# Head 0 in one job of all query columns, with the dummy matmuls at the start placed anew

## The diff under test

Head 0 becomes one job of 8 blocks; its query row is spread in one go into two other PSUM banks, and its first score tile is filled in three pieces. Two of head 1's value products stay ahead of the scores, six go behind the third tile of head 0. Some PSUM slots change their banks, ScalarE copies the rest of the value weights later, and VectorE's splits come ahead of head 1's scores. Of the sixteen dummies ahead of the wait for `ln_shift` eleven stay; two are put ahead of the first `score_weights` and three ahead of the second.

```diff
-WARM_UP = (16, 2)
+WARM_UP = (11, 2)
...
-FIRST_PARTS = ((0, T // 2), (T // 2, T))
-JOBS = [(0, *part) for part in FIRST_PARTS] + [(h, 0, T) for h in range(1, H - 2)] + [(h, *part) for part in PARTS for h in (H - 2, H - 1)]
+JOBS = [(h, 0, T) for h in range(H - 2)] + [(h, *part) for part in PARTS for h in (H - 2, H - 1)]
...
-        r0_ps = [banks[:, 2, :], banks[:, 5, :]]
+        r0_ps = bank_pair(6)
...
-        rt_ps = banks[0:H * T, 3, 0:P]
-        w_rest_ps, bout_ps = [banks[:, 6, :], banks[:, 1, 0:2 * D]], slot_b[:, (H - 2) * D:(H - 1) * D]
+        rt_ps = banks[0:H * T, 5, 0:P]
+        w_rest_ps, bout_ps = [banks[:, 1, :], banks[:, 2, 0:2 * D]], slot_b[:, (H - 2) * D:(H - 1) * D]
...
+        def second_slot(t):
+            if t < EARLY_SECOND:
+                return banks[:, 2, (2 + t) * P:(3 + t) * P]
+            return banks[:, 3 + t // (T // 2), t % (T // 2) * P:(t % (T // 2) + 1) * P]
...
+        EARLY_SECOND = 2
...
             def second_values(*tiles):
                 for t in tiles:
-                    last = pe.matmul(block(slot_b, t), block(h0_t, t), w_val[:, 1, :], start=True, stop=True)
-                    if t % (T // 2) == T // 2 - 1:
+                    if t == EARLY_SECOND:
+                        pe.wait_ge(values_ready, values_done(0, T - 1))
+                    last = pe.matmul(second_slot(t), block(h0_t, t), w_val[:, 1, :], start=True, stop=True)
+                    if t in (EARLY_SECOND - 1, T - 1):
                         last.then_inc(z_ready, 1)
...
-            def spread_rows(i):
+            def spread_rows():
 
                 pe.wait_ge(r_col_ready, 1)
-                if i == 1:
-                    pe.wait_ge(values_ready, T)
-                for t in range(T // 2):
-                    column = r_col[:, 0, i * T // 2 + t:i * T // 2 + t + 1]
-                    last = pe.matmul(block(r0_ps[i], t), column.to_broadcast([P, P]), ident, start=True, stop=True)
-                last.then_inc(r0_product, 1)
+                for t in range(T):
+                    last = pe.matmul(block(r0_ps, t), r_col[:, 0, t:t + 1].to_broadcast([P, P]), ident, start=True, stop=True)
+                    if t % (T // 2) == T // 2 - 1:
+                        last.then_inc(r0_product, 1)
...
+            def keep_busy(n):
+                for _ in range(n):
+                    pe.matmul(banks[:, 1, 0:P], ones[:, :], ones[:, :], start=True, stop=True)
+
             pe.wait_ge(ident_ready, 1)
             turn_h0(0)
             turn_h0(1)
             pe.wait_ge(vecs_loaded[0], 16)
+            keep_busy(2)
             score_weights(0)
             turn_h0(2)
             first_value_weights()
             turn_h0(3)
+            keep_busy(3)
             score_weights(1)
             score_bias()
...
-            other_value_weights(5, H)
+            other_value_weights(5, 6)
             pe.wait_ge(k_max_ready, 1)
             pe.matmul(km_ps, k_max[:, :].to_broadcast([H, P]), ident[0:H, 0:H], start=True, stop=True).then_inc(k_max_spread, 1)
-            second_values(4, 5, 6, 7)
-            pe.wait_ge(w_rest_ready, 1)
-            second_values(0)
-            spread_rows(0)
-            second_values(1, 2, 3)
-            pe.wait_ge(w_rest_ready, 2)
+            other_value_weights(6, H)
+            second_values(*range(EARLY_SECOND))
+            spread_rows()
...
                     for i in range(end - first):
                         if j + t == 0 and i == 2:
+                            pe.wait_ge(first_cols_filled, 2)
+                        if j + t == 0 and i == 3:
+                            pe.wait_ge(w_rest_ready, 1)
+                        if j + t == 0 and i == 4:
                             pe.wait_ge(tile_filled, 1)
+                        if j + t == 0 and i == 6:
+                            pe.wait_ge(w_rest_ready, 2)
+                            pe.wait_ge(values_ready, 1 + EARLY_SECOND)
...
-                    attend(j, {4: [turn_query_rows, lambda: spread_rows(1)]} if j == 0 else {})
+                    attend(j, {2: [turn_query_rows], 3: [lambda: second_values(*range(EARLY_SECOND, T))]})
...
+            scale_values(0, range(1))
+            act.wait_ge(w_product, 2)
+            copy(w_rest[:, 0:4 * D], w_rest_ps[0]).then_inc(w_rest_ready, 1)
+            act.wait_ge(w_product, 3)
+            act.wait_ge(z_ready, 1)
+            copy(w_rest[:, 4 * D:], w_rest_ps[1]).then_inc(w_rest_ready, 1)
+            scale_values(1, range(EARLY_SECOND))
+            scale_values(0, range(1, T))
             store_query_rows()
-            scale_values(1)
             copy(h0_hi, h0_t[:, :]).then_inc(h0_hi_ready, 1)
+            act.wait_ge(w_rest_ready, 2)
+            copy(w_val_hi, w_rest).then_inc(w_val_hi_ready, 1)
+            scale_values(1, range(EARLY_SECOND, T))
...
-                    dve.wait_ge(pv_ready, 1)
-                if h == 0:
-                    dve.wait_ge(r0_product, j + 1)
+                    dve.wait_ge(p_ready, 1)
                 elif JOB_OF_HEAD[h] == j:
                     dve.wait_ge(r_loaded[h % R_ROWS], 16 * ((h - 1) // R_ROWS + 1))
                 for t in range(T):
@@ -1034,16 +1057,17 @@
                         dve.wait_ge(adj_loaded[t // 2], 16)
                     if T * j + t >= RING:
                         dve.wait_ge(tile_used, T * j + t + 1 - RING)
-                    rows = r0_ps[j] if h == 0 else r_row[h % R_ROWS][:, cols]
-                    spans = (cols,)
+                    scores, edges = ring[:, tile_slot(j, t), cols], adj_t[:, t, cols]
                     if j + t == 0:
-                        spans = (slice(0, QUARTER), slice(QUARTER, HALF))
-                    for span in spans:
-                        last = dve.scalar_tensor_tensor(out=ring[:, tile_slot(j, t), span],
-                                                        in0=rows[:, span.start - cols.start:span.stop - cols.start],
-                                                        scalar=p_col[:, t, h:h + 1], in1=adj_t[:, t, span], op0=ALU.max,
-                                                        op1=ALU.mult)
-                        last.then_inc(tile_filled if span.stop == cols.stop else first_cols_filled, 1)
+                        for a, b in ((0, QUARTER), (QUARTER, HALF), (HALF, N)):
+                            dve.wait_ge(r0_product, 1 if b <= HALF else 2)
+                            dve.scalar_tensor_tensor(out=scores[:, a:b], in0=r0_ps[:, a:b], scalar=p_col[:, t, h:h + 1],
+                                                     in1=edges[:, a:b], op0=ALU.max, op1=ALU.mult)\
+                               .then_inc(tile_filled if b == N else first_cols_filled, 1)
+                        continue
+                    rows = r0_ps if h == 0 else r_row[h % R_ROWS][:, cols]
+                    dve.scalar_tensor_tensor(out=scores, in0=rows, scalar=p_col[:, t, h:h + 1], in1=edges, op0=ALU.max,
+                                             op1=ALU.mult).then_inc(tile_filled, 1)
...
             score_tiles(0)
-            score_tiles(1)
             dve.wait_ge(h0_t_ready[0], 1)
             dve.wait_ge(h0_t_ready[1], 1)
             dve.wait_ge(h0_hi_ready, 1)
             dve.tensor_tensor(h0_lo, h0_t[:, :], h0_hi.bitcast(F32), ALU.subtract).then_inc(h0_split, 1)
-            add_head(0)
             dve.wait_ge(w_val_hi_ready, 1)
             dve.tensor_tensor(w_val_lo, w_rest, w_val_hi.bitcast(F32), ALU.subtract).then_inc(w_val_split, 1)
+            score_tiles(1)
             for j in range(len(JOBS)):
-                if j == 0:
-                    score_tiles(2)
-                elif j < 3:
+                if j < 2:
                     add_head(j)
                     score_tiles(j + 2)
```

More of the change, by code:

```diff
@@ L273, in build @@
         r0_product, w_rest_ready = sem("r0_product"), sem("w_rest_ready")
+        p_ready = sem("p_ready")
         r_loaded = [sem(f"r_loaded{i}") for i in range(R_ROWS)]
@@ L316, in tile_slot @@
         def tile_slot(j, t):
-            return (T * j + t) % RING
+            return (T * (j + 1) + t) % RING
         def token_columns(part):
@@ L331, in build @@
         DIST_AHEAD = len(EARLY_DIST_STEPS) + len(DIST_STEPS)
+        EARLY_SECOND = 2
         def values_done(h, t):
-            if h < 2:
-                return T * h + t + 1
+            if h == 0:
+                return t + 1 + (EARLY_SECOND if t else 0)
+            if h == 1:
+                return T + t + 1
             return T * 2 * (h // 2) + T * (t // (T // 2)) + 2 * (t % (T // 2)) + h % 2 + 1
@@ L747, in _ @@
             copy(w_kq.rearrange("p (i h) -> p h i", i=2), w_kq_ps[:, :, 0:2]).then_inc(w_kq_ready, 1)
[L749 to L752, removed]
             def query_columns(n, heads):
@@ L758, in query_columns, with scale_values @@
                 act.activation(r_col[:, heads, :], r_col[:, heads, :], ACT.Square, scale=HALF_C).then_inc(r_col_ready, 1)
-            query_columns(1, slice(0, 1))
```

(23 more changed lines are left out.)

## What the kernel has to compute

```python
h = max(layernorm(x), 0)
feat = (h @ fc_w + fc_b)                  # 8 heads of 128
q, k = feat @ q_w + q_b, feat @ k_w + k_b # one number per node and head
logits = leaky_relu(q + k.T + (1 - adj) * -1e9, 0.01)
out = softmax(logits) @ feat              # per head
x = x + sigmoid(out @ fp_w + fp_b + h)
# then a second layer (convolution, distance kernel, gated unit) on x
```

## Baseline

| what | before |
|---|---|
| time, median of 3 runs | 201.01 us (200.83 to 201.82) |
| span of the profiled execution, slowest core (core 6) | 199.5 us |
| spans of the eight cores | 198.5 to 199.5 us |
| TensorE busy | 193.5 us (97%) |
| VectorE busy | 171.3 us (86%) |
| ScalarE busy | 70.6 us (35%) |
| mean granted TensorE clock, by core | 0.995 to 1.000 |
| the two largest lines of the chain that ended last | score products L563 58%, convolution L611 9% |

### Its profile

How to read it: one execution, slowest core, us unless ns; L and a number is a source line. 1 busy time by engine, 2 the same in 40 slices (tenths; PEclk the granted TensorE clock), 3 DMA queues, 4 the chain that set the end, 5 groups by cost and what they waited for, 6 DMA issues and landing times.

```text
span 199.5 us, 3893 instructions; the slowest of 8 cores (198.5 to 199.5 us)
## 1 busy us (share of the span) xinstructions
PE 193.5 (97%) x1559; PEld 186.4 (93%) x1559; DVE 171.3 (86%) x343; ACT 70.6 (35%) x161; POOL 13.3 (7%) x23
## 2 busy tenths in 40 slices
PE   7899999999999999999999999999999999999992
PEld 7899899999999999999999999999999899887892
DVE  0936599999999999999999997867788799999585
ACT  2508290400400304140040040003755894963441
POOL 1150000400000000000000042001111000000000
PEclk9999999999999999999999999999999999999999
DMA  5999449404030120300400000000120011000003
GB/s 149 234 325 333 156 78 335 180 3 105 0 108 0 57 52 0 108 0 0 110 0 0 3 0 0 3 0 0 24 33 14 8 20 15 3 0 0 0 0 105
DMA packets 8304, 12.78 MB, mean 64 GB/s; under 512 B 5152, under 2 KB 5984, under 8 KB 7648
## 3 DMA queue, kind: packets, MB, share of 16 engines
q1 hardware_dynamic: 8064, 12.26, 20.9%
q10 hardware_dynamic: 224, 0.30, 0.4%
HBM read 11.47 MB, written 0.56 MB: 60 GB/s over the span
## 4 chain that ended last, share of the span: by engine, by line
PE 93%; DMA 4%; SPq 1%; issue 0%; DVE 0%; ACT 0%
PE banks L563 58%; PE banks L611 9%; PE banks L663 5%; PE banks L681 4%; DMA fc_t<-in_fc_t 4%; PE banks L725 2%; PE banks L652 2%; PE banks L474 1%; PE banks L475 1%; PE banks L476 1%; PE banks L455 1%; PE banks L461 1%; PE banks L486 1%; PE banks L588 1%; PE banks L581 1%; PE banks L449 1%
## 5 line engine op out<-in xcount | busy, mean ns | idle before, releaser
L563 PE MATMUL banks<-values,ring 128*128 128x129 f32 x1024 | 116.2, 275 | 0.1
L563 PEld LDWEIGHTS banks<-values,ring 128*128 128x128 f32 x1024 | 115.2, 192 | 0.3 <-issue 0.2
L1042 DVE SCALAR_TENSOR_TENSOR ring<-r_row,p_col,adj_t 128x1024 f32<-128x1024 f32 (+2 forms) x72 | 70.6, 1043 | 3.7 <-PE banks L563 3.5
L789 ACT ACTIVATE values<-banks,v_scale 128x128 f32<-128x128 f32 x48 | 13.0, 381 | 31.3 <-PE banks L476 31.3
L1065 DVE SCALAR_TENSOR_TENSOR y<-banks,rden,y 128x128 f32<-128x128 f32 x64 | 17.6, 343 | 0.4
L1042 DVE SCALAR_TENSOR_TENSOR ring<-banks,p_col,adj_t 128x512 f32<-128x512 f32 (+1 forms) x17 | 10.9, 712 | 2.7 <-DMA adj_t<-in_adj_t 2.2
L731 ACT ACTIVATE values<-v_col 128x8 f32<-128x8 f32 x8 | 1.4, 212 | 32.7 <-PE banks L476 32.1
L1166 DVE TENSOR_TENSOR ring<-ring,adj_t 128x1024 f32<-128x1024 f32 x8 | 9.8, 1220 | 0.5 <-ACT ring L909 0.5
L731 ACT ACTIVATE kern_hi_tiles<-ring 128x1024 fp32r<-128x1024 f32 x8 | 8.5, 1060 | 4.3 <-DVE ring L1166 4.2
L1175 DVE TENSOR_TENSOR kern_lo_tiles<-ring,kern_hi_tiles 128x1024 fp32r<-128x1024 f32 x8 | 9.8, 1220 | 0.0
L611 PE MATMUL banks<-conv_hi 128*128 128x256 f32 (+1 forms) x34 | 8.4, 285 | 0.0
(11 more groups left out here) (218 smaller groups left out, 270.1 us busy)
## 6 DMA issues: line engine op xcount, KB each, us to landing
adj_t<-in_adj_t SPq DMA_DIRECT2D x4, 1024.0 KB, 14.4
r_row<-r_rows SPq DMA_DIRECT2D x7, 512.0 KB, 4.9
layer<-in_raw SPq DMA_DIRECT2D x1, 1472.0 KB, 11.1
fc_t<-in_fc_t SPq DMA_DIRECT2D x2, 256.0 KB, 6.3
out_t<-ring SPq DMA_DIRECT2D x4, 128.0 KB, 1.8
fp<-in_fp SPq DMA_DIRECT2D x1, 384.0 KB, 8.6
late<-in_late SPq DMA_DIRECT2D x1, 368.0 KB, 11.6
ring<-x_blocks SPq DMA_DIRECT2D x16, 20.0 KB, 1.9
```

Of the source, the lines that this page charges most:

```text
L563: last = pe.matmul(o_block(j, i), block(scores, first + i), values[h % 4][:, t, :], start=(t == 0 and i % 3 == 0), stop=(t == T - 1), skip ...
L789: act.activation(values[h % 4][:, t, 0:D], slot_b[:, (2 * i + h % 2) * D:(2 * i + h % 2 + 1) * D], ACT.Copy, scale=v_scale[:, t, h:h + 1]) ...
L1042: last = dve.scalar_tensor_tensor(out=ring[:, tile_slot(j, t), span], in0=rows[:, span.start - cols.start:span.stop - cols.start], scalar= ...
```

## Expected

TensorE was taken to bound the kernel, so only its holes count. Gains of 0.40 and 0.28 us less 0.2 for new waits, with zero at the start, gave about 0.5 us: 200.5 us, range 199.7 to 201.7.

## On the chip

About level: a run takes 0.21% more time than it did.

| what | after | before |
|---|---|---|
| time, median of 22 runs | 201.48 us (201.10 to 203.30) | 201.04 us (200.83 to 201.82) |
| ratio, after to before | 1.0021 (95%: 1.0013 to 1.0029) | |
| the profiled execution: its time, its slowest core's span | 201.54, 199.8 us (core 1) | 199.5 us (core 6) |
| TensorE, VectorE, ScalarE busy | 194.5, 170.4, 70.4 us | 193.5, 171.3, 70.6 us |

The change made the kernel slower by 0.21% (the medians differ by 0.44 us), where 0.5 us of gain was forecast; the range held the time, the direction was missed. Ratios leave out the few executions in which the cores of one die ran slower at a lower granted clock.

The account below looks back on a forecast made before the run.

Parts of the forecast that it names:

- the start was counted at zero: Kernel start: five fewer first dummies, five added (1.1 us) fit into earlier transposes and the 0.80 us weights wait; zero change.
- 0.40 us was lost before in the first 32 score records: Head 0's first 32 records: 3.97 us against 3.57 at 112 ns each; the 0.40 us lost counted as gain.
- 0.28 us of waiting for the fifth tile would go: Head 0's fifth tile, late by its adjacency: asked for some 5 us later, so 0.28 us of waiting is gained.
- took back 0.2 us for new small waits: Head 0: 0.2 us taken off the gain for the second tile's mask and ScalarE's longer list.
- its tiles arrive ahead of TensorE: Head 1: VectorE's masks arrive ahead of TensorE, which takes 14.29 us for 64 products; only TensorE's holes count.
- the first score product would start where it did: Head 0: first score product stays near 18.5 us; six value records fewer (0.67 us) swapped for eight spreads (about 0.9 us).
- The loss that was named as the other side: Before the shift: a hole keeps TensorE slow 4 us longer on the slowest core, losing 1.3 us; about 201.8 us.
- The estimate that the eleven end near 4.8 us: First dummies: at 168 ns a record eleven end near 4.8 us, while the shift comes only at 5.77.

## Looking back

### Why the prediction missed the direction

The forecast was a gain of 0.5 us in head 0 and nothing at the start. The change cost about 0.4 us (ratio 1.0021, 1.0013 to 1.0029), and the main cause is the five added dummies: each is two records of 112 ns that TensorE must pass before it can go on, 1.12 us in all, and on most cores no wait was there to take them. The second cause is a pause of TensorE ahead of head 0's second score tile, worth 0.36 us, that VectorE's slower delivery made.

**The step that failed: the start was counted at zero, since the first transposes would come earlier by five dummies, and the five added ones would fit into that and into the 0.80 us wait for the weights.** The 0.80 us wait was a row of one core. Of the eight cores before, five had none and two had 0.2 us. A core without it reads, in the timeline of the kernel before (core 3):

```profile
9.35 0.38 PE L432 MATMUL banks<-vecs,h 128*128 128x128 f32 x2
9.57 1.00 PE L492 MATMUL banks<-vecs,fc_t 128*128 128x64 f32 x8
```

Its second row, the second group of score weights, carries no idle time. So the stretch from the first transposes to the products of keys, queries and first values (the keys' products, for short) grew from 3.45 to about 4.60 us on such cores. The earlier start paid back less than that, 0.79 us on the mean core against 0.98, since the transposes are then bounded by `x_in` and its shift: with eleven dummies TensorE sat idle 0.2, 0.3, 0.7 and 1.0 us for the shift on four cores. This is one of them (core 5 of the kernel after):

```profile
1.05 4.24 PE L435 MATMUL banks<-ones 128*128 128x128 f32 x22 [1.05 <-POOL minus_half L397]
6.28 0.71 PE L435 MATMUL banks<-ones 128*128 128x128 f32 x4 [1.00 <-DVE ln_shift L989]
6.89 0.63 PE L441 MATMUL banks<-vecs,h 128*128 128x128 f32 x4
```

Taking the five out again while keeping eleven first brought the kernel from 201.48 to 200.90 us (0.9991 of the kernel before, 0.997 to 1.0012), with the keys' products 0.67 us earlier. The dummies placed anew by themselves, with head 0 still in two jobs, could not be told from the kernel before by time (1.0004, 0.9991 to 1.0016), nor could the one job by itself, with the old dummies (1.0005, 0.9995 to 1.0016); so the weight given to each rests on taking it out, and on the stretches. The five did one thing: they filled the wait of the core that had one. That gains nothing, as the weights land no earlier for it, and the cores where the weights had landed paid for all ten records. Since the time is that of whichever core is last, the slowest core changed from one that waited for weights to one whose `x_in` came late and that then had all the dummies to pass. Its first reading of `x_in` starts at 5.37 us, that of the slowest core before at 4.88:

```profile
4.88 0.69 DVE L962 TENSOR_REDUCE x_sum<-x_in 128x4 f32<-128x512 f32 x1 [4.88 <-DMA x_in<-in_x]
...
5.37 0.69 DVE L987 TENSOR_REDUCE x_sum<-x_in 128x4 f32<-128x512 f32 x1 [5.37 <-DMA x_in<-in_x]
```

**The step that 0.40 us was lost before in the first 32 score records, and would be won.** Mis-sized. A row of a group ends with its last record, which lasts 0.275 us though the next may start 0.112 after it: 31 x 0.112 + 0.275 is 3.75, so 0.22 of the 3.97 was lost. Nor was it won: after the change the row takes 4.26 us, and with both causes removed it still takes 3.90.

**The step that 0.28 us of waiting for the fifth tile would go.** The wait was real, and it went, but again it was not one of every core. On five of eight the stretch from the first score product to head 2's values took 15.89 us; on three it took 0.3 to 0.8 us more, two of them waiting for the fifth tile and one for the seventh. The later demand for the tile made all cores equal, at 16.64.

**The step that took back 0.2 us for new small waits, the second tile's among them.** Too small. The work in that stretch after is 14.29 + 0.36 + 1.34 = 15.99 us of its 16.64, so 0.65 is not work. VectorE starts on the first tile at 18.04, gives it in 1.53 us and the second in 1.27, so that one is there at 20.77; TensorE, from 18.67, needs 16 records or 1.79 us for the first and would be through at 20.46. Its weight loads in slices of 0.2 us (busy time, number, granted clock, DMA share, GB/s; slowest core of the kernel after) show both holes, a short one when the first tile's last piece is awaited and one of more than 0.2 us ahead of the second:

```profile
19.40:19.60 0.20, 0.20 (x2) 1.00 1.29 451
19.60:19.80 0.20, 0.18 (x3) 1.00 0.59 205
...
20.40:20.60 0.20, 0.20 (x2) 1.00 1.06 410
20.60:20.80 0.20, 0.00 (x0) 1.00 0.40 164
20.80:21.00 0.20, 0.12 (x2) 1.00 0.90 328
```

The profile puts the second hole down to ScalarE, whose value scaling ended last ahead of it, in the second of these rows:

```profile
18.23 1.16 ACT L795 ACTIVATE values<-banks,v_scale 128x128 f32<-128x128 f32 x4
...
20.88 1.86 PEld L582 LDWEIGHTS banks<-values,ring 128*128 128x128 f32 x16 [0.29 <-ACT values L795]
```

But by the kernel's order the values of head 0's second tile are the third of the four in the first row, done by 19.39 us, and the hole went when VectorE's work alone was changed. The rates alone, 1.27 us of VectorE against 1.79 of TensorE for a tile, had hidden that VectorE starts these tiles with hardly a lead: that its tiles arrive ahead of TensorE was read from head 1, and it does not hold for the first tiles of head 0. With the second tile given in two pieces and nothing else changed the stretch fell to 16.28 and the time to 201.19 us (1.0000 of the kernel before, 0.9990 to 1.0011), which makes this the second cause, 0.36 us against the 0.67 of the added dummies. With the added dummies out and the second tile in two pieces the kernel took 200.36 us, 0.9960 (0.9947 to 0.9974) of the kernel before: a gain of 0.8 us, where 0.5 was forecast for the change as it stood.

**The step that the first score product would start where it did.** The path to it was nearly right, with 6.81 us from the keys' products instead of 7.01; but the keys' products themselves started 0.19 us later on the mean core.

**Not in the forecast:** the last part, from head 2's values to the end, shortened from 164.91 to 164.53 us on the mean core, so the whole lost less than its first 35 us say. It comes with the job, not with the dummies (164.59 with head 0 in one job and the old dummies, 164.83 with head 0 in two jobs and the new ones). A pause of VectorE of 0.30 us that nothing in the profile explains stands in the waits of the kernel before on all eight cores, and in none after; it is likely most of the difference:

```profile
DVE ring L1129 <- issue: 0.3, 1, 0.3
```

Its cause stays open. Eight more VectorE instructions ahead of it did not bring it back. On core 1 an instruction transfer did run near it, but over 0.6 us behind it, and one ran in the kernel after as well, where there was no pause. The Trainium skill says that fetching the next block of instructions is mostly hidden (page "Runtime: NRT & Kernel Launch", section "Instruction fetch mechanics"); the trace agrees as far as these two transfers go, as the profile shows no unexplained pause of VectorE behind either. The other thing that the job changes there, the PSUM banks in which the last job sums (the parity of the job's number), was not tried apart.

**The loss that was named as the other side, a pause ahead of the shift that keeps TensorE at the slow pace for some 4 us more, did not happen, but a piece of it may have on one core.** Behind its pause of 1.00 us the core shown above had the normal pace: four records of transposes in 0.63 us, against 0.60 before. The core that ended last (core 1) was slower:

```profile
1.05 5.06 PE L435 MATMUL banks<-ones 128*128 128x128 f32 x22 [1.05 <-POOL minus_half L397]
...
6.32 1.14 PE L435 MATMUL banks<-ones 128*128 128x128 f32 x4 [0.21 <-DVE ln_shift L989]
```

Its first 22 records took 230 ns each, about twice the later 112 and so the pace of 1.2 GHz instead of 2.4, and the four behind its pause of 0.21 us took 1.14 us instead of 0.71, some 0.4 us more. That is about as much as it ended behind the other core with a late `x_in` (199.8 and 199.5 us). The granted clock of the profile reads 1.00 over the first 24 us of every core and does not show this. Whether the pause delayed the faster pace there is not settled: all 22 records ahead of it were slow already, and in the run with sixteen dummies and head 0 in one job a core without a pause had its first transposes as late as 7.94 us. The Trainium skill says that the clock is throttled by default, that activity releases it, and that the moment varies between runs (page "TensorE: Matmul & The Clock Gate", section "What's actually happening"); the trace agrees in the two paces, and the moment varies here between cores of one execution: in the kernel before the last slow record started at 4.4 us on one core and at 6.3 on another. The estimate that the eleven end near 4.8 us, from a mean of 168 ns over slow and fast records, was too early: 5.3 and 6.1 us on these two cores.

### What to carry to other kernels

A wait that the profile of the slowest core shows must be looked for on all cores before work is put into it: filler is paid in full wherever the wait is missing, and here that was five cores of eight, with 0.2 us of wait on two more. When a producer's pieces grow, its lead over the consumer has to be counted again for the first two or three pieces, not only by the rates; here one more split of the second tile, which makes VectorE slower, gave 0.36 us. And the length of a group's row holds the tail of its last matmul, which is no loss.

### What the runs showed of the hardware

VectorE's maximum and product on 128x1024 float32 took 1.27 us from PSUM and 1.28 from SBUF; in two instructions of 512 columns it took 1.40. TensorE's first 22 records took 230 ns each on the slowest core of the kernel after, 112 later, at a granted clock that read 1.00 throughout; one core had its usual pace again behind a pause of 1.00 us. In the two profiles the slowest cores waited for their first input until 4.88 and 5.37 us, a spread as large as all that the change moves.
